# Two channels of a depthwise convolution in one full-width matmul, with the halo as a second set of rows

## The chip, the cores and the metric

The kernel runs on the 8 cores of one Trainium2 chip. Each core convolves all channels for itself and then makes its own 32 of the 256 output channels. The metric is the device time in microseconds (us) of the slowest core.

## What is computed

32 images of 256 channels and 56 x 56 pixels go through a depthwise 3 x 3 convolution, a normalisation over all pixels of a channel, a soft choice between four experts for each pixel, and a second normalisation with the input added back. What matters here is the first line:

```python
y = jax.lax.conv_general_dilated(x, dw_w, window_strides=(1, 1), padding=((1, 1), (1, 1)), feature_group_count=C,
                                 dimension_numbers=('NCHW', 'OIHW', 'NCHW'))
y = jax.nn.relu(_batchnorm(y, bn1_scale, bn1_bias))
...
expert_out = jnp.einsum('nchw,eoc->neohw', y, expert_w)
mixed = jnp.einsum('neohw,nehw->nohw', expert_out, weights)
out = jax.nn.relu(_batchnorm(mixed, bn2_scale, bn2_bias) + residual)
```

## The kernel before

An image is cut into 8 x 8 pixel patches, 7 x 7 of them. A channel then is 64 positions in a patch times 7 x 7 x 32 = 1568 columns (patch and image), and the convolution of one channel is a matrix of taps, from window positions to the 64 positions, times the columns. The window of a patch is 10 x 10, so 36 positions beyond the patch itself, the halo, come from the patch below, beside and diagonally. Channels are taken in 128 pairs (two channels that lie 128 apart).

**First stage, 128 pairs.** A buffer of the ring `x_ring` (four slots) holds for both channels of a pair, side by side in the columns, 128 rows: 64 of the patch (partitions 32 to 95), the row below (0 to 15), the corner and the columns beside (96 to 127). SP's queue loads the 64 rows (L338, `load_patch`) when `conv_done` says that the slot's last pair is through, and the edge of the picture (L329, L330). The rows below are copied from the patch, one column block on, by ACT for channel 0 (L590) and by POOL for channel 1 (L547); DVE copies the columns beside (L714). POOL's queue loads the corner straight from memory (L316, twice 18 KB), and ACT's queue the ends of the corner (L323, L324). All of these are awaited before TensorE's first matmul of the pair (the waits ahead of L456).

TensorE takes the columns in four quarters of 392. For each quarter it issues one matmul a channel, 128 rows by 64 columns of taps, to the PSUM partitions of that channel:

```python
for j in range(COLS // SUB):
    for h in range(2):
        done = nc.tensor.matmul(psum[p % 2][h * POS:(h + 1) * POS, j * BANK:j * BANK + SUB],
                                taps_at[:, block % 2, 2 * (p % BLOCK_PAIRS) + h, :],
                                x_ring[:, s, h, j * SUB:(j + 1) * SUB], start=True, stop=True)
```

ACT brings the result out of PSUM into a ring `stage` (L610), DVE takes its statistics (L752, L756), SP stores 1376 of the 1568 columns (L370), and POOL copies the last 192 columns to where they are kept in SBUF (L563, `kept_columns`). PSUM is in two halves, one for each of two pairs.

The matrices of taps are made on TensorE as well (`place_part`, L430): bf16 matmuls with 27 rows, on four row groups of the array in turn, place the taps of a block of 8 pairs in four parts of 16 matmuls. The parts of the next block stand behind four of a block's pairs (`PART_PAIRS`), and ACT copies each to `taps_at` (L604).

The order on every engine is the order of the program; there is no scheduler. `AHEAD = 2` sets how far the copies run ahead of the matmuls.

**Second stage, 99 units of 8 tiles.** The convolved pixels come back from memory, SP loading three units ahead; ACT normalises (L629), TensorE multiplies with the experts' weights (L490), and ACT and DVE choose and mix. In its first 32 units SP also writes the kept columns to memory in 16 flushes. **Tail.** After the second normalisation the input is added: seven of 16 pieces on TensorE (L510, L522, L523: full-width fp32 matmuls with the identity), the others on DVE.

Of the kernel before, what the change touches and what calls it, by code (L numbers as in the profile page):

```python
# [25 lines left out]
bf16 = mybir.dt.bfloat16  # L26
# [9 lines left out]
P = 128  # L36
# [14 lines left out]
X_SLOTS, STAGE_SLOTS = 4, 4  # L51
# [10 lines left out]
CORNER_FROM, CORNER_AT, CORNER_STEP = len(TOP) - 4, QUAD // 2, 4
UNUSED = (-1, -1)


WINDOW = [(r + SIDE, c) for r, c in TOP] + [UNUSED] * (QUAD - CORNER_AT) + BASE + [(r, c + SIDE) for r, c in SOURCE]
for _i, (_r, _c) in enumerate(TOP[CORNER_FROM:]):
    WINDOW[CORNER_AT + _i * CORNER_STEP] = (_r + SIDE, _c + SIDE)
LAST_ROW = slice(BELOW_AT, BELOW_AT + len(TOP), 2)
LAST_COL = slice(SOURCE.index((0, 0)), SOURCE.index((SIDE - 1, 0)) + 1)  # L70
BESIDE_LAST_COL = slice(BESIDE_AT + LAST_COL.start, BESIDE_AT + LAST_COL.stop)
CORNER_LAST_ROW = slice(WINDOW.index((SIDE, SIDE + 1)), QUAD, 2 * CORNER_STEP)
CORNER_LAST_COL = slice(WINDOW.index((SIDE, SIDE)), QUAD, CORNER_STEP)
LAST_COL_ROWS = [r for r, c in SOURCE[LAST_COL]] + [r for r, c in WINDOW[CORNER_LAST_COL]]
_USED = [w for w in WINDOW if w != UNUSED and max(w) < SIDE + HALO]
assert len(WINDOW) == P and BELOW_AT + len(TOP) == CORNER_AT and len(BASE) == POS
assert set(_USED) == {(r, c) for r in range(SIDE + HALO) for c in range(SIDE + HALO)} and len(_USED) == len(set(_USED))
assert WINDOW[LAST_ROW] == [(SIDE, c) for c in reversed(range(SIDE))] and all(c == 0 for r, c in SOURCE[LAST_COL])
assert WINDOW[CORNER_LAST_ROW] == [(SIDE, SIDE + 1), (SIDE, SIDE)] and all(c == SIDE for r, c in WINDOW[CORNER_LAST_COL])
# [4 lines left out]
PLACE = POS // ROW_GROUPS * P  # L84
BLOCK_PAIRS = 8
BLOCK_CH = 2 * BLOCK_PAIRS
BLOCKS = PAIRS // BLOCK_PAIRS
AT_ONCE = 16
PARTS = POS // AT_ONCE
OF_GROUP = AT_ONCE // ROW_GROUPS  # L90
PART_COLS = OF_GROUP * BLOCK_CH
AHEAD = 2
PART_PAIRS = [i for i in range(BLOCK_PAIRS) if i % 3][:PARTS]
PREPARE_AT = 4
KEPT = 192
KEPT_FIRST = 88
# [36 lines left out]
TAPS_SIZE = 2 * BLOCK_CH * POS  # L133
# [10 lines left out]
assert sum(BANK_TILES) == PIECE_TILES and max(BANK_TILES) * OWN <= BANK and PAIRS % FLUSHES == KEPT_FIRST % FLUSH_PAIRS == 0  # L144
assert TILE_FROM[-1] == ALL_TILES and SENT_TILES * P == POS * SENT


def build(nc, x, x_last_row, x_last_col, taps, term_masks, taps_place, bn1s, bn1b, proj, projT, projb, protoT, gamma,
# [8 lines left out]
    with ctx:  # L157
# [125 lines left out]
        below_copied_pool = sem("below_copied_by_pool")  # L283
        beside_copied = sem("beside_copied")
# [18 lines left out]
        HALO_LOADS, CORNER_LOADS = 16 * 4, 16 * 2  # L303

        def wait_cleared(engine, p):

            if p < X_SLOTS // 2:
                engine.wait_ge(cleared, p + 1)
            elif p < X_SLOTS:
                engine.wait_ge(cleared_pool, p + 1 - X_SLOTS // 2)  # L310

        def load_corner(queue, p):

            s = p % X_SLOTS
            for h in range(2):
                queue.dma_start(x_rows[CORNER_AT:QUAD:CORNER_STEP, s, h * GRID:(h + 1) * GRID - 1, 0:GRID_ROW - N],  # L316
                             x[p, CORNER_FROM:len(TOP), h].rearrange("o (y q) -> o y q", q=GRID_ROW)[:, 1:, N:]
                             ).then_inc(corner_in[s], 16)

        def load_corner_ends(queue, p):  # L320

            s, across = p % X_SLOTS, len(TOP) // 2
            queue.dma_start(x_ring[CORNER_LAST_ROW, s, :, DOWN:COLS - N], x_last_row[p, across - 2:across, :, N:]).then_inc(halo_in[s], 16)  # L323
            queue.dma_start(x_rows[CORNER_LAST_COL, s, :, GRID_ROW - N:], x_last_col[p, SIDE:]).then_inc(halo_in[s], 16)  # L324
# [623 lines left out]
```

## Time and profile before

| | |
|---|---|
| median of 3 runs | 1269.75 us (1267.3 to 1270.65) |
| the profiled execution | 1281.88 us |
| its span, on the slowest core (6) | 1280.1 us; the other cores 1256.1 to 1270.5 |
| busy, of that span | TensorE 1012.6 us, DVE 997.8, ACT 721.4, POOL 560.7 |
| moved by DMA | 345.44 MB, mean 270 GB/s |

The span goes from the first to the last instruction of a core. Busy time is the time in which at least one instruction of an engine ran; matmuls overlap, so that the mean length of one (566 ns on line 458) is more than the time from one to the next. An fp32 matmul has two records. A share of the whole span is a mean over two stages with different limits; the rows further down are therefore read by stage.

### The profile page before, as it was taken

The page shows a single profiled execution, that of the slowest core. Times are in us where ns is not written, and L with a number is a line of the kernel's source. Part 1 is how long each engine was busy: PE and PEld are TensorE (multiplying, and loading weights), DVE is VectorE, ACT ScalarE, POOL GpSimd, SP SyncE. Part 2 cuts the span into 40 slices and gives each one's busy share as a digit, 9 for nine tenths or more (in the row PEclk, how much of TensorE's full clock was granted, in tenths as well). Part 3 has the DMA queues.
Part 4 walks back from the last instruction along what each step waited for, and adds up shares of the span by engine and source line. Part 5 has one row for each costly group of instructions (what it writes and reads, how often), then busy time and mean ns, then how long its engine had stood idle before and what let it go on. Part 6 is the DMA issues. An engine that isn't in the chain of part 4 may idle for free.

```text
span 1280.1 us, 18192 instructions; the slowest of 8 cores (1256.1 to 1280.1 us)
## 1 busy us (share of the span) xinstructions
PE 1012.6 (79%) x6364; PEld 741.1 (58%) x6364; DVE 997.8 (78%) x2055; ACT 721.4 (56%) x756; POOL 560.7 (44%) x534
## 2 busy tenths in 40 slices
PE   3766666666666667667667999999999999999867
PEld 1322232232332223223327998999999999999834
DVE  6876877677777777777785777778888889989896
ACT  3555655555555555565555555556666666666535
POOL 6777877777878778787860000000000000000065
PEclk9888998888899888997998999999999999999989
DMA  6999999999999999999978798886666666667367
GB/s 177 324 309 318 321 317 302 308 298 311 311 307 308 299 309 314 311 317 303 330 275 241 234 265 248 258 271 220 223 223 224 224 223 224 225 222 242 117 232 307
DMA packets 110505, 345.44 MB, mean 270 GB/s; under 512 B 35728, under 2 KB 55376, under 8 KB 102224
## 3 DMA queue, kind: packets, MB, share of 16 engines
q1 hardware_dynamic: 97760, 338.66, 81.0%
q0 software_dynamic: 8192, 4.81, 1.8%
q10 hardware_dynamic: 4464, 0.83, 0.3%
q8 instruction: 51, 0.84, 0.3%
q14 instruction: 38, 0.31, 0.1%
HBM read 228.56 MB, written 115.61 MB: 269 GB/s over the span
## 4 chain that ended last, share of the span: by engine, by line
PE 45%; DMA 39%; DVE 5%; POOL 5%; ACT 3%; issue 3%; SPq 1%; ACTq 0%; POOLq 0%; DVEq 0%
PE psum L490 32%; DMA taps_x_kept_then_mixture<-in_x 31%; PE psum L458 11%; DMA n_conv_then_y_then_x_own<-conv_scratch 6%; POOL taps_x_kept_then_mixture L547 5%; ACT n_conv_then_y_then_x_own L610 1%; DMA taps_x_kept_then_mixture<-in_x_last_col 1%; ACT n_conv_then_y_then_x_own L629 1%; DVE taps_x_kept_then_mixture L866 1%; DVE psum L864 1%; DVE taps_x_kept_then_mixture L826 1%; PE psum L510 0%; PE psum L522 0%; DVE stats L800 0%; ACT taps_x_kept_then_mixture L590 0%
## 5 line engine op out<-in xcount | busy, mean ns | idle before, releaser
L458 PE MATMUL psum<-taps_x_kept_then_mixture 128*64 128x392 f32 x2048 | 427.2, 566 | 215.5 <-POOL taps_x_kept_then_mixture L547 122.5
L490 PE MATMUL psum<-xperts_projection_linear,n_conv_then_y_then_x_own 128*128 128x196 f32 x3136 | 525.7, 330 | 13.0 <-ACT n_conv_then_y_then_x_own L629 12.8
L490 PEld LDWEIGHTS psum<-xperts_projection_linear,n_conv_then_y_then_x_own 128*128 128x128 f32 x3136 | 520.8, 190 | 17.7 <-ACT n_conv_then_y_then_x_own L629 12.4
L458 PEld LDWEIGHTS psum<-taps_x_kept_then_mixture 128*64 128x64 f32 x2048 | 183.1, 155 | 422.0 <-issue 335.1
L547 POOL COPY taps_x_kept_then_mixture<-taps_x_kept_then_mixture 16x1344 f32<-16x1344 f32 x128 | 320.0, 2500 | 122.7 <-DMA taps_x_kept_then_mixture<-in_x 121.5
L714 DVE COPY taps_x_kept_then_mixture<-taps_x_kept_then_mixture 32x2688 f32<-32x2688 f32 x128 | 203.7, 1592 | 149.7 <-DMA taps_x_kept_then_mixture<-in_x 149.5
L590 ACT ACTIVATE taps_x_kept_then_mixture<-taps_x_kept_then_mixture 16x1344 f32<-16x1344 f32 x128 | 169.2, 1322 | 208.9 <-DMA taps_x_kept_then_mixture<-in_x 208.7
L752 DVE BATCH_NORM_STATS2 ept_and_stats_then_x_own<-n_conv_then_y_then_x_own 128x6 f32<-128x392 f32 x512 | 252.3, 555 | 11.5 <-ACT n_conv_then_y_then_x_own L610 7.6
L573 POOL TENSOR_TENSOR ept_and_stats_then_x_own<-ept_and_stats_then_x_own,affine 128x1568 f32<-128x1568 f32 (+2 forms) x5 | 14.2, 2862 | 559.6 <-DVE shift_rest L853 559.6
L629 ACT ACTIVATE n_conv_then_y_then_x_own<-n_conv_then_y_then_x_own,affine 128x1024 f32<-128x1024 f32 (+1 forms) x198 | 232.2, 1220 | 20.6 <-DMA n_conv_then_y_then_x_own<-conv_scratch 20.4
L610 ACT ACTIVATE n_conv_then_y_then_x_own<-psum 128x1568 f32<-128x1568 f32 x128 | 188.7, 1475 | 44.1 <-PE psum L458 37.5
L316 POOL DMA_DIRECT2D taps_x_kept_then_mixture<-in_x x256 | 153.0, 602 | 3.4 <-issue 3.4
L826 DVE TENSOR_TENSOR taps_x_kept_then_mixture<-psum,gates 128x1024 f32<-128x1024 f32 (+1 forms) x99 | 120.1, 1213 | 3.4
L643 ACT ACTIVATE exps<-distance_beyond_nearest,gamma_signs 128x32 f32<-128x32 f32 (+1 forms) x99 | 31.8, 321 | 155.9 <-DVE distance_beyond_nearest L818 155.9
L640 ACT ACTIVATE taps_x_kept_then_mixture<-psum 128x512 f32<-128x512 f32 (+1 forms) x99 | 58.5, 590 | 48.8 <-PE psum L490 48.8
L830 DVE TENSOR_TENSOR taps_x_kept_then_mixture<-taps_x_kept_then_mixture 128x512 f32<-128x512 f32 (+1 forms) x99 | 67.7, 684 | 3.0
L814 DVE TENSOR_REDUCE q_norm<-taps_x_kept_then_mixture 128x8 f32<-128x512 f32 (+1 forms) x99 | 66.3, 670 | 0.0
L812 DVE TENSOR_TENSOR distances<-psum,constant_of_distance 128x32 f32<-128x32 f32 (+1 forms) x99 | 18.9, 191 | 49.1 <-ACT taps_x_kept_then_mixture L640 47.7
L831 DVE TENSOR_TENSOR taps_x_kept_then_mixture<-taps_x_kept_then_mixture 128x256 f32<-128x256 f32 (+1 forms) x99 | 41.8, 422 | 3.4
L563 POOL COPY taps_x_kept_then_mixture<-n_conv_then_y_then_x_own 128x192 f32<-128x192 f32 x88 | 34.8, 395 | 13.3 <-ACT n_conv_then_y_then_x_own L610 8.1
L430 PEld LDWEIGHTS psum<-tap_terms,taps_x_kept_then_mixture 27*128 27x128 bf16 x1024 | 10.8, 92 | 50.4 <-issue 50.4
L604 ACT ACTIVATE taps_x_kept_then_mixture<-psum 128x256 f32<-128x256 f32 x60 | 23.1, 384 | 29.8 <-PE psum L430 28.6
(112 smaller groups left out, 426.2 us busy)
## 6 DMA issues: line engine op xcount, KB each, us to landing
taps_x_kept_then_mixture<-in_x SPq DMA_DIRECT2D x128, 784.0 KB, 13.8
conv_scratch<-n_conv_then_y_then_x_own SPq DMA_DIRECT2D x128, 688.0 KB, 13.7
n_conv_then_y_then_x_own<-conv_scratch SPq DMA_DIRECT2D x85, 1024.0 KB, 6.6
n_conv_then_y_then_x_own<-conv_of_last_columns SPq DMA_DIRECT2D x12, 1024.0 KB, 5.7
out<-taps_x_kept_then_mixture SPq DMA_DIRECT2D x15, 784.0 KB, 3.8
conv_of_last_columns<-taps_x_kept_then_mixture SPq DMA_DIRECT2D x11, 768.0 KB, 10.6
ept_and_stats_then_x_own<-in_x_own SPq DMA_DIRECT2D x7, 784.0 KB, 6.6
taps_x_kept_then_mixture<-in_x POOLq DMA_DIRECT2D x256, 18.0 KB, 6.5
```

What stands on the lines that cost most here:

```text
L316: queue.dma_start(x_rows[CORNER_AT:QUAD:CORNER_STEP, s, h * GRID:(h + 1) * GRID - 1, 0:GRID_ROW - N], x[p, CORNER_FROM:len(TOP), h].rearra ...
L458: done = nc.tensor.matmul(psum[p % 2][h * POS:(h + 1) * POS, j * BANK:j * BANK + SUB], taps_at[:, block % 2, 2 * (p % BLOCK_PAIRS) + h, :] ...
L490: done = nc.tensor.matmul(unit_psum(u)[:, t, 0:COLUMNS], y[:, u % CV_SLOTS, g, t * P:(t + 1) * P], weights[:, g, :], start=g == 0, stop=g ...
L547: nc.gpsimd.tensor_copy(x_ring[BELOW_AT:BELOW_AT + len(TOP), p % X_SLOTS, 1, 0:DOWN], x_ring[BASE_AT:BASE_AT + len(TOP), p % X_SLOTS, 1, G ...
L590: nc.scalar.activation(x_ring[BELOW_AT:BELOW_AT + len(TOP), p % X_SLOTS, 0, 0:DOWN], x_ring[BASE_AT:BASE_AT + len(TOP), p % X_SLOTS, 0, GR ...
L610: nc.scalar.activation(stage[:, p % STAGE_SLOTS].rearrange("p (j q) -> p j q", q=SUB), psum[p % 2][:, :].rearrange("p (j q) -> p j q", q=B ...
L629: nc.scalar.activation(here, here, ACT.Relu, bias=aff1[:, 1, g:g + 1], scale=aff1[:, 0, g:g + 1]).then_inc(y_ready, 1)
L714: nc.vector.tensor_copy(x_rows[BESIDE_AT:P, s, :, 0:GRID_ROW - N], x_rows[BASE_AT:BASE_AT + QUAD, s, :, N:]).then_inc(beside_copied, 1)
L752: done = nc.vector.bn_stats(st1[:, p % STAGE_SLOTS, 6 * j:6 * (j + 1)], stage[:, p % STAGE_SLOTS, j * SUB:(j + 1) * SUB])
L814: nc.vector.tensor_reduce(out=q_norm[:, 0:n], in_=squares[:, 0:n], axis=AX.X, op=ALU.add).then_inc(summed_q, 1)
L826: nc.vector.tensor_tensor(prod[:, 0:n], here[:, :, 0:EXPERT_COLS].rearrange("p t (e o) -> p t e o", e=E), gates[:, 0:n].unsqueeze(3).broad ...
L830: step(nc.vector.tensor_tensor(prod[:, 0:n, 0:E // 2], prod[:, 0:n, 0:E // 2], prod[:, 0:n, E // 2:], ALU.add))
```

## The change

- The 64 rows of a patch of **both** channels now fill all 128 partitions, row and channel in turn, in 1568 columns (`x_ring[:, s, 0]`). The halo is a second set of 128 rows in the same slot (`x_ring[:, s, 1]`): 64 below, 32 beside, 32 at the corner.
- A pair is still 8 matmuls over 392 columns, now of 128 rows by 128 columns of taps: four over the patch (`a = 0`, `start`), which wait for the patch alone, and four over the halo (`a = 1`, `stop`), added in PSUM, which wait for the copies and the edges.
- The rows below are one copy on ACT (64 rows, 1344 columns), those beside one on DVE (32 rows, 1344 columns) and a small one for the picture's edge from a buffer of its own (`edge`), and the corner one copy on POOL, which takes what DVE wrote. The two corner loads of 18 KB a pair are gone; one of 0.25 KB stays.
- Taps: blocks of 4 pairs in place of 8. A part places one channel of each pair of a block, with 92 matmuls of 4 columns, and ACT takes it out with three copies. 31 blocks with two parts each are placed inside the stage. The table `place` has 3330 columns for 2048.
- The ring has five slots. 160 columns are kept for 192, so SP stores 1408 a pair; a flush in the second stage has 640 KB for 768. The number of units stays 99.
- SP loads the edges behind its store; ACT's queue loads them for the first two pairs.

```diff
-X_SLOTS, STAGE_SLOTS = 4, 4
+X_SLOTS, STAGE_SLOTS = 5, 4
...
-BLOCK_PAIRS = 8
-BLOCK_CH = 2 * BLOCK_PAIRS
+BLOCK_PAIRS = 4
+BLOCK_CH = G * BLOCK_PAIRS
...
-PART_PAIRS = [i for i in range(BLOCK_PAIRS) if i % 3][:PARTS]
+PART_PAIRS = [1, 2]
...
-KEPT = 192
-KEPT_FIRST = 88
+OF_PATCH = POS // ROW_GROUPS
+OF_BOTTOM = HALO * SIDE // ROW_GROUPS
+OF_RIGHT = SIDE - HALO
+PLACED = OF_PATCH + OF_BOTTOM + OF_RIGHT
+def placed_by(group):
+    bottom = POS - HALO * SIDE + OF_BOTTOM * group
+    return ([(o, BASE) for o in range(OF_PATCH * group, OF_PATCH * (group + 1))]
+            + [(o, AROUND) for o in range(bottom, bottom + OF_BOTTOM)]
+            + [(SIDE * r + SIDE - HALO + group, AROUND) for r in range(OF_RIGHT) if group < HALO])
+PLACE = PLACED * P + 2
+KEPT = 160
+KEPT_FIRST = 80
...
-                sp.dma_start(x_ring[BASE_AT:BESIDE_AT, p % X_SLOTS], x[p]).then_inc(patch_in[p % X_SLOTS], 16)
+                sp.dma_start(x_ring[:, p % X_SLOTS, 0], x[p].rearrange("o h q -> (o h) q")).then_inc(patch_in[p % X_SLOTS], 16)
...
                     sp.wait_ge(conv_done, p + 1)
                     load_patch(p + X_SLOTS)
-                    load_last(sp, p + X_SLOTS)
                 sp.wait_ge(conv_kept, p + 1)
                 sp.dma_start(conv[p], stage[:, p % STAGE_SLOTS, 0:SENT]).then_inc(conv_out[p % STAGE_SLOTS], 16)
+                if p + X_SLOTS < PAIRS:
+                    load_last(sp, p + X_SLOTS)
...
+            def place_part(block, part, half):
+                for n in range(PLACED):
+                    for group in range(ROW_GROUPS):
+                        if n < len(placed_by(group)):
+                            rows, to = slice(32 * group, 32 * group + GROUP_ROWS), group * BANK + SUB + n * BLOCK_PAIRS
+                            at = 2 + n * P - part
+                            done = nc.tensor.matmul(psum[half][:, to:to + BLOCK_PAIRS],
+                                                    place[rows, at:at + P],
+                                                    tap_terms[rows, block * BLOCK_CH + part:(block + 1) * BLOCK_CH:G],
+                                                    start=True, stop=True)
...
-                pe.wait_ge(below_copied, p + 1)
-                pe.wait_ge(below_copied_pool, p + 1)
-                pe.wait_ge(beside_copied, p + 1)
-                pe.wait_ge(halo_in[s], HALO_LOADS * (p // X_SLOTS + 1))
-                pe.wait_ge(corner_in[s], CORNER_LOADS * (p // X_SLOTS + 1))
-                for j in range(COLS // SUB):
-                    for h in range(2):
-                        done = nc.tensor.matmul(psum[p % 2][h * POS:(h + 1) * POS, j * BANK:j * BANK + SUB],
-                                                taps_at[:, block % 2, 2 * (p % BLOCK_PAIRS) + h, :],
-                                                x_ring[:, s, h, j * SUB:(j + 1) * SUB], start=True, stop=True)
+                pe.wait_ge(patch_in[s], 16 * (p // X_SLOTS + 1))
+                for a in range(2):
+                    if a == 1:
+                        pe.wait_ge(below_copied, p + 1)
+                        pe.wait_ge(beside_copied, 2 * (p + 1))
+                        pe.wait_ge(corner_copied, p + 1)
+                        pe.wait_ge(halo_in[s], HALO_LOADS * (p // X_SLOTS + 1))
+                        pe.wait_ge(corner_in[s], 16 * (p // X_SLOTS + 1))
+                    for j in range(COLS // SUB):
+                        done = nc.tensor.matmul(psum[p % 2][:, j * BANK:j * BANK + SUB],
+                                                taps_at[:, block % 2, p % BLOCK_PAIRS, a].rearrange("p h o -> p (h o)"),
+                                                x_ring[:, s, a, j * SUB:(j + 1) * SUB], start=a == 0, stop=a == 1)
...
+            def copy_corner(p):
+                if p >= AHEAD + 1:
+                    pool.wait_ge(kept_copied, p - AHEAD)
+                pool.wait_ge(beside_copied, 2 * (p + 1))
+                nc.gpsimd.tensor_copy(x_ring[CORNER_AT:P, p % X_SLOTS, 1, 0:DOWN],
+                                      x_ring[BESIDE_AT:CORNER_AT, p % X_SLOTS, 1, GRID_ROW:]).then_inc(corner_copied, 1)
...
-                nc.vector.tensor_copy(x_rows[BESIDE_AT:P, s, :, 0:GRID_ROW - N],
-                                      x_rows[BASE_AT:BASE_AT + QUAD, s, :, N:]).then_inc(beside_copied, 1)
+                nc.vector.tensor_copy(x_rows[BESIDE_AT:CORNER_AT, s, GRID:, 0:GRID_ROW - N],
+                                      x_rows[0:QUAD, s, 0:GRID, N:]).then_inc(beside_copied, 1)
+                dve.wait_ge(edge_in[s], 16 * (p // X_SLOTS + 1))
+                nc.vector.tensor_copy(x_rows[BESIDE_AT:CORNER_AT, s, GRID:, GRID_ROW - N:],
+                                      edge[BESIDE_AT:CORNER_AT, s]).then_inc(beside_copied, 1)
```

How this stands on TensorE, for pairs 1 and 2 with the part behind each, before (64x392 is a matmul of 64 columns of taps over 392 data columns, the names in brackets are the semaphores that the row waits for):

```order
L458 MATMUL psum<-taps_x_kept_then_mixture 64x392 [waits halo_loaded1,beside_copied,corner_loaded1,below_copied_by_pool,below_copied]
L458 MATMUL psum<-taps_x_kept_then_mixture 64x392 x7
L430 MATMUL psum<-tap_terms,taps_x_kept_then_mixture 128x16 x16
L458 MATMUL psum<-taps_x_kept_then_mixture 64x392 [waits beside_copied,halo_loaded2,below_copied_by_pool,corner_loaded2,below_copied,conv_kept]
L458 MATMUL psum<-taps_x_kept_then_mixture 64x392 x7
L430 MATMUL psum<-tap_terms,taps_x_kept_then_mixture 128x16 x16
```

and the same two pairs now:

```order
L488 MATMUL psum<-taps_x_kept_then_mixture 128x392 [waits patch_loaded1]
L488 MATMUL psum<-taps_x_kept_then_mixture 128x392 x3
L488 MATMUL psum<-taps_x_kept_then_mixture 128x392 [waits halo_loaded1,corner_copied,corner_loaded1,beside_copied,below_copied]
L488 MATMUL psum<-taps_x_kept_then_mixture 128x392 x3
L459 MATMUL psum<-tap_terms,taps_x_kept_then_mixture 128x4 x92
L488 MATMUL psum<-taps_x_kept_then_mixture 128x392 [waits patch_loaded2,conv_kept]
L488 MATMUL psum<-taps_x_kept_then_mixture 128x392 x3
L488 MATMUL psum<-taps_x_kept_then_mixture 128x392 [waits halo_loaded2,corner_copied,corner_loaded2,beside_copied,below_copied]
L488 MATMUL psum<-taps_x_kept_then_mixture 128x392 x3
L459 MATMUL psum<-tap_terms,taps_x_kept_then_mixture 128x4 x92
```

The eight matmuls of a pair stay eight but are twice as wide, the waits for copies moved behind the first four, and a part grew from 16 rows to 92. On SP's queue, for pair 0, before:

```order
L338 DMA taps_x_kept_then_mixture<-in_x 64x3136 [waits conv_done]
L329 DMA taps_x_kept_then_mixture<-in_x_last_row 8x2x224
L330 DMA taps_x_kept_then_mixture<-in_x_last_col 8x14x32
L370 DMA conv_scratch<-_then_conv_then_y_then_x_own 128x1376 [waits conv_kept]
L338 DMA taps_x_kept_then_mixture<-in_x 64x3136 [waits conv_done]
```

and now:

```order
L366 DMA taps_x_kept_then_mixture<-in_x 128x1568 [waits conv_done]
L395 DMA conv_scratch<-_then_conv_then_y_then_x_own 128x1408 [waits conv_kept]
L354 DMA taps_x_kept_then_mixture<-in_x_last_row 12x224
L354 DMA taps_x_kept_then_mixture<-in_x_last_row 4x224
L355 DMA taps_x_kept_then_mixture<-in_x_last_col 16x224
L357 DMA taps_x_kept_then_mixture<-in_x_last_row 4x192
L366 DMA taps_x_kept_then_mixture<-in_x 128x1568 [waits conv_done]
```

The patch goes to 128 rows in place of 64, the store moved ahead of the edge loads, and those are four in place of two.

## Rows read from the trace of the kernel before

**Rows 1.** The page, busy tenths and GB/s in 40 slices of 32 us.

```profile
PE   3766666666666667667667999999999999999867
...
DMA  6999999999999999999978798886666666667367
GB/s 177 324 309 318 321 317 302 308 298 311 311 307 308 299 309 314 311 317 303 330 275 241 234 265 248 258 271 220 223 223 224 224 223 224 225 222 242 117 232 307
```

**Rows 2.** Line 458 on core 6, then core 4: duration in ns, first and last start.

```profile
L458 PE MATMUL psum<-taps_x_kept_then_mixture x2048: 492/493/916, 20.2 to 666.4; 128*64 128x392 f32 x187
...
L458 PE MATMUL psum<-taps_x_kept_then_mixture x2048: 492/493/916, 20.4 to 654.5; 128*64 128x392 f32 x187
...
core 4: 1259.2 us, clock 0.941
```

**Rows 3.** The chain that ended last: start us, us, what.

```profile
20.18 8.42 PE psum L458 x32
...
300.35 12.34 DMA taps_x_kept_then_mixture<-in_x
...
312.81 2.62 POOL taps_x_kept_then_mixture L547
...
315.63 4.55 PE psum L458 x16
...
320.44 12.62 DMA taps_x_kept_then_mixture<-in_x
```

**Rows 4.** Timeline of PE: start us, us, line, operation, how many records.

```profile
11.72 0.66 PE L430 MATMUL psum<-tap_terms,taps_x_kept_then_mixture 27*128 27x16 bf16 x64 [11.72 <-DVE tap_terms L707]
...
28.53 0.26 PE L430 MATMUL psum<-tap_terms,taps_x_kept_then_mixture 27*128 27x16 bf16 x16
28.87 2.85 PE L458 MATMUL psum<-taps_x_kept_then_mixture 128*64 128x392 f32 x16
```

**Rows 5.** Windows: length, busy us of each engine, PEclk, DMA share, GB/s.

```profile
100.00:600.00 500.00, 335.28 (x2342) 147.42 (x2338) 367.96 (x583) 284.86 (x243) 392.58 (x389) 0.90 0.96 309
668.00:845.00 177.00, 161.20 (x940) 156.49 (x940) 125.46 (x338) 98.91 (x125) 0.35 (x1) 0.97 0.84 252
845.00:1180.00 335.00, 334.94 (x2020) 334.74 (x2020) 290.66 (x741) 201.00 (x254) 0.00 (x0) 1.00 0.68 226
```

**Rows 6.** The chain again, full-width fp32 matmuls of second stage and tail.

```profile
845.09 340.05 PE psum L490 x2048
...
1265.23 0.65 PE psum L522 x2
...
1267.67 2.64 PE psum L510 x8
```

**Rows 7.** Groups by line and shape: busy us, mean ns, idle before.

```profile
L547 POOL COPY taps_x_kept_then_mixture<-taps_x_kept_then_mixture 16x1344 f32<-16x1344 f32 x128 | 320.0, 2500 | 122.7 <-DMA taps_x_kept_then_mixture<-in_x 121.5
...
L714 DVE COPY taps_x_kept_then_mixture<-taps_x_kept_then_mixture 32x2688 f32<-32x2688 f32 x128 | 203.7, 1592 | 149.7 <-DMA taps_x_kept_then_mixture<-in_x 149.5
L610 ACT ACTIVATE n_conv_then_y_then_x_own<-psum 128x1568 f32<-128x1568 f32 x128 | 188.7, 1475 | 44.1 <-PE psum L458 37.5 <-issue 2.8
...
L590 ACT ACTIVATE taps_x_kept_then_mixture<-taps_x_kept_then_mixture 16x1344 f32<-16x1344 f32 x128 | 169.2, 1322 | 208.9 <-DMA taps_x_kept_then_mixture<-in_x 208.7
...
L563 POOL COPY taps_x_kept_then_mixture<-n_conv_then_y_then_x_own 128x192 f32<-128x192 f32 x88 | 34.8, 395 | 13.3 <-ACT n_conv_then_y_then_x_own L610 8.1
...
L604 ACT ACTIVATE taps_x_kept_then_mixture<-psum 128x256 f32<-128x256 f32 x60 | 23.1, 384 | 29.8 <-PE psum L430 28.6 <-issue 0.8
```

**Rows 8.** Page and DMA view: records of engines, packets of a queue, issues to landing (us).

```profile
PE 1012.6 (79%) x6364; PEld 741.1 (58%) x6364; DVE 997.8 (78%) x2055; ACT 721.4 (56%) x756; POOL 560.7 (44%) x534
...
q8 instruction: 51, 0.84, 0.3%
...
taps_x_kept_then_mixture<-in_x SPq DMA_DIRECT2D x128, 784.0 KB, 13.8
...
term_of_partition<-in_term_masks SPq DMA_DIRECT2D x1, 1.5 KB, 1.7
```

More of the change, by code:

```diff
@@ L62 @@
[L62 to L76, printed above, removed]
+BASE = CORNER + LEFT + TOP + INNER
+BELOW = [(r + SIDE, c) for r, c in BASE[:QUAD]]
+BESIDE = [(r, c + SIDE) for r, c in BASE[:QUAD // G]]
@@ new lines, with rows_of @@
+AROUND = BELOW + BESIDE + [(r + SIDE, c) for r, c in BESIDE]
+BELOW_ROWS, BESIDE_AT, CORNER_AT = 2 * QUAD, 2 * QUAD, 3 * QUAD
+def rows_of(first, count):
+    return slice(G * first, G * (first + count))
+ACROSS = SIDE - HALO
+LAST_ROWS = [(slice(0, ACROSS), rows_of(AROUND.index((SIDE, SIDE - 1)), ACROSS)),
+             (slice(ACROSS, SIDE), rows_of(AROUND.index((SIDE, 1)), HALO))]
+CORNER_LAST_ROW = rows_of(AROUND.index((SIDE, SIDE + 1)), HALO)
+BESIDE_LAST_COL = rows_of(AROUND.index((0, SIDE)), SIDE)
@@ L77 @@
+LAST_CORNER = rows_of(AROUND.index((SIDE, SIDE)), 1)
+LAST_COL_ROWS = list(range(SIDE)) + [SIDE]
+_USED = BASE + [w for w in AROUND if max(w) < SIDE + HALO]
+assert len(BASE) == len(AROUND) == POS and len(CORNER + LEFT) == QUAD // G
 assert set(_USED) == {(r, c) for r in range(SIDE + HALO) for c in range(SIDE + HALO)} and len(_USED) == len(set(_USED))
-assert WINDOW[LAST_ROW] == [(SIDE, c) for c in reversed(range(SIDE))] and all(c == 0 for r, c in SOURCE[LAST_COL])
-assert WINDOW[CORNER_LAST_ROW] == [(SIDE, SIDE + 1), (SIDE, SIDE)] and all(c == SIDE for r, c in WINDOW[CORNER_LAST_COL])
+assert [w for _, rows in LAST_ROWS for w in AROUND[rows.start // G:rows.stop // G]] == [(SIDE, c) for c in reversed(range(SIDE))]
@@ L81 @@
+assert AROUND[CORNER_LAST_ROW.start // G:CORNER_LAST_ROW.stop // G] == [(SIDE, SIDE + 1), (SIDE, SIDE)]
+assert AROUND[BESIDE_LAST_COL.start // G:BESIDE_LAST_COL.stop // G] == [(r, SIDE) for r in range(SIDE)]
 TERMS = 3
@@ L131 @@
 TERM_AT = 32
-TAPS_SIZE = 2 * BLOCK_CH * POS
+TAPS_SIZE = 2 * BLOCK_PAIRS * 2 * G * POS
 X_SIZE = X_SLOTS * 2 * COLS
@@ L423, in _ @@
             pe.wait_ge(terms_ready, 1)
[L425 to L431 removed]
+            def place_part(block, part, half):
[8 more added lines that the diff above has]
+                                                    start=True, stop=True)
                 return done
             for part in range(PARTS):
[L435 to L440 removed]
+                place_part(0, part, part).then_inc(placed, 1)
+            pe.wait_ge(placed_act, PART_COPIES)
+            pe.wait_ge(placed_dve, PART_COPIES)
             for p in range(PAIRS):
@@ L598, in _ @@
                     act.wait_ge(placed, 1)
-                    for part in range(PARTS // 2):
-                        nc.scalar.activation(part_places(0, part), part_psum(0, part * PART_COLS), ACT.Copy).then_inc(placed_act, 1)
+                    copy_part(by_act, 0, 0, 0, placed_act)
             for p in range(PAIRS):
@@ L870, in places @@
 def places():
[L872 to L878 removed]
+    at = np.zeros((P, PLACE), np.float32)
+    for group in range(ROW_GROUPS):
+        for n, (o, window) in enumerate(placed_by(group)):
+            for t in range(TAPS):
+                w = (o // SIDE + t // 3, o % SIDE + t % 3)
+                if w in window:
+                    for term in range(TERMS):
+                        at[32 * group + term * TAPS + t, 2 + n * P + G * window.index(w)] = 1.0
     return at.astype(mybir.dt.np(bf16))
```

154 lines of the change are left out of this document (71 added, 83 removed).

## Prediction

> **What bounds the kernel now.** I read the busy slices first. [rows 1] In the first half (32 us a slice) the DMA engines stand at 9 tenths in almost every slice and TensorE at 6 or 7; in the second half TensorE is at 9. So there are two long stages with different limits, and the change touches the first: 128 pairs of channels are convolved there. On core 6 its matmuls (line 458) run from 20.2 us to about 666.9 (last start 666.4 plus half a us), which is 646.7 / 128 = 5.05 us a pair; on core 4 from 20.4 to 655.0. [rows 2]
>
> The chain of waits says what those 5.05 us are. It repeats one loop: a patch load of some 12.5 us, the POOL copy of 2.62, the matmuls of the pair, and the next load. [rows 3] Load issued at 300.35, next one at 320.44: 20.1 us for a ring of four buffers, again 5 us a pair. The chain names line 458 with 4.55 us, but the work of a pair is shorter: 2.85 us, as the PE timeline shows for pairs that run back to back. [rows 4] Over 100 to 600 us the DMA share is 0.96 at 309 GB/s while TensorE is busy 335 of 500 us. [rows 5] So the first stage is paced by transfers, with TensorE idle a third of the time. In the second stage, 845 to 1185 us, one unbroken run of 2048 matmul records takes 340 us at a granted clock of 1.00: TensorE is the limit there. [rows 5, 6]
>
> **The matmuls.** Before, a pair is 8 matmuls of 128 rows by 64 columns, one for each channel and quarter; the two channels go to the two halves of the array and overlap. The page counts two records for a matmul (128 x 8 x 2 = 2048), so 16 records take 2.85 us. [rows 4] Now a pair is 8 matmuls of 128 by 128 columns over the same 392 data columns: four over the patch rows, four over the halo rows, added in PSUM. Nothing is left to run beside them, for each fills the array. What does a full-width fp32 matmul cost? The tail of this kernel has them: 4 matmuls of 416, 384, 384 and 384 columns (mean 392; 8 records) take 2.64 us, and one of 384 takes 0.65. [rows 6] That is 0.66 us for 392 columns, twice the 0.36 of a narrow one (2.85 / 8). The second stage agrees: 340.05 / 2048 = 0.166 us a record for 196 columns, so 0.332 for 392. A pair becomes 8 x 0.66 = **5.28 us**, 128 of them 676 us. That alone is more than the 646.7 us that the stage takes today with all its waits.
>
> **The placed taps.** Before, 60 parts inside the stage issued 16 small bf16 matmuls each. Now blocks have 4 pairs, so there are 31 x 2 = 62 parts of 92 matmuls (20 for each of the four row groups, and 6 more for two of them). They stand behind the pair's matmuls, ahead of the signal and of the next pair. No row shows 92. Sixteen take 0.26 us and 64 take 0.66, so one more costs (0.66 - 0.26) / 48 = 8.3 ns; 92 give 0.26 + 76 x 0.0083 = 0.89, and 0.08 lie between a part and the next pair. [rows 4] I take 0.97 us, 62 x 0.97 = **60 us**. Ends: 0.26 a part if only the moved columns count (92 x 4 is no more than 64 x 16; 16 us in all), and 92/16 x 0.26 = 1.5 if a small matmul always costs what it does in a part of 16 (93 us). I choose by the 64, because it is the longest run.
> The Trainium skill (TensorE: Matmul & The Clock Gate, "Wait — 56ns, not 53.3ns?") puts a floor of about 25 ns between the starts of small matmuls. By that a part would be 92 x 25 ns = 2.3 us and the sum some 82 us larger; the run of 64 disagrees, with four row groups in turn.
>
> **Start.** Taps now come before patch 0 and are 833 KB for 512, while DVE clears 224 columns a row where it cleared 3136. The first half of pair 0 needs only its patch. I take 16 us for the first pair (between 12 and today's 20), and 3 us more because the first two pairs took 8.42 us where 5.7 would be usual. [rows 3, 4]
>
> **What hides.** Per pair a patch (784 KB), 704 KB of results for 688, and about 31 KB of edges for 70: 1519 KB for 1542. At today's 309 GB/s that is 5.03 us, under the new 5.28 + 60/128 = 5.75, so the 16 KB more per pair costs nothing while TensorE paces; were it to stop pacing, 128 x 16 KB at 309 GB/s is 7 us. A fifth buffer lets a patch be asked for five pairs ahead: 13.8 us to land [rows 8], at most 2.0 on DVE, 2.5 on POOL [rows 7], 18.3 us against 4 x 5.75 + 2.64 = 25.6 until the halo half of that pair needs them. SP now stores before it loads the edges, four issues instead of two; they are needed three pairs later. ACT has 1.48 + 1.32 and a half of three small copies of at most 0.38 each; POOL 2.50 + 0.40 and one issue for two; DVE its statistics, one copy of 1344 columns a row (between half of 1.59 and all of it) and a small one: each under 5 us. [rows 7] Rows don't count there, columns do: 128 rows of 192 columns take POOL 0.40 us, 16 rows of 1344 take 2.50. Where a copy waits for another it is DVE, then POOL (the corner comes from what DVE wrote); that chain has the 7 us of slack above.
>
> **Second stage.** 16 flushes of 640 KB for 768. They lie in 668 to 845 us, where TensorE is busy 161 of 177 us [rows 5]; at most these 16 us could come back, for a sixth less flush I take 3.
>
> **Sum.** 16 + 3 + 676 + 60 = 755 us for the end of the first stage, 88 later than on core 6. Against the profiled execution: 1281.9 + 88 - 3 = 1367. That execution lies 12 us over the median of the runs, and its slowest core is late in the stage that transfers pace (666.9 for 655.0 on core 4); with TensorE pacing, cores should end it together. From the end of line 458 to the end core 4 needs 1259.2 - 655.0 = 604 us and core 6 613; with 607, 755 + 607 - 3 and 1.8 outside the span are 1361. I forecast **1360 us**, slower by 7%. Its own range is 1318 to 1402: the ends of a part (-44 and +33), the start (-4 and +4), and on the high side some waits of TensorE for late patches.
>
> **Rivals.**
> *Transfers pace on, and faster.* If a full-width matmul cost no more than a narrow one, a pair would be 2.85 + 0.47 = 3.3 us on TensorE, the ring of five would end the latency loop of 20 us for four, and the bytes would decide: 1519 KB at the best slice of 330 GB/s [rows 1] are 4.7 us, 602 us for the stage, 45 less than now: 1225. It decides from the point where one matmul falls below (5.05 - 0.47) / 8 = 0.57 us. For it: idle TensorE and full DMA engines. Against it: 0.65 and 0.66 in three places. [rows 6] 4%; 2% more for ending near 0.57, no difference.
> *TensorE's instructions don't arrive.* A part issues 184 instructions in under a us. Queue q8 brought 51 packets of 0.84 MB in all, for the 2 x 6364 PE records: some 250 to a packet. [rows 8] If every part ran dry and waited for a packet, at 1.7 us (the landing of the smallest load [rows 8]) this adds 62 x 1.7 = 105: 1465. Against it: the 64 placements at the start, 128 instructions, ran through at 0.66 us. 5%.
> *The clock is not granted.* The first stage had 0.90, the run of matmuls in the second 1.00, the 2.4 GHz level throughout, with all eight cores in it. [rows 5] If dense matmuls in the first stage were held at 0.90, 676 / 0.90 adds 75: 1435. 3%.
> The Trainium skill (TensorE: Matmul & The Clock Gate, Part 1) says that dense matmuls on three cores of a die bring it to 13/16 of the clock. By that 676 us would be 832; here the second stage's 1.00 disagrees.
>
> **Chances.** The forecast's case has 86%, the rivals the rest. About 0.3% (4 us) is what a measurement of this kernel can tell from no change: faster 4%, within it 2%, slower 94%. I leave the range at 1318 to 1402, which holds some 80%; the rest goes to the rivals and to a part outside its ends.
>
> **What will show it.** Right: 16 records of the new matmul line in about 5.3 us; TensorE near 9 tenths through the first stage with the clock at 1.0; DMA share down to some 0.85 there; the chain one unbroken run of matmuls; the first stage ending near 755 us on all cores. Wrong: a pair in under 4.6 us; parts of 92 over 1.6 us; TensorE idle for POOL, DVE or a patch between pairs; a granted clock that stays at 0.9.

## The result, and the profile after the change

The changed kernel takes 1367.94 us (median of 4 runs) against 1270.2 us: a ratio of 1.0784, interval 1.0737 to 1.0831, so slower by 98 us. The forecast was 1360 us. The profiled execution took 1366.5 us, and its slowest core, core 1, has a span of 1364.5.

The page, with the answers to [rows 1] and [rows 8] (slices of 34 us):

```profile
PE 1316.8 (97%) x11228; PEld 988.0 (72%) x11228; DVE 959.8 (70%) x2186; ACT 720.2 (53%) x883; POOL 315.9 (23%) x412
...
PE   5999999999999999999999799999999999999957
...
PEclk9999999999999999999999799999999999999979
DMA  8888888888888888888886588888666666666457
...
q8 instruction: 89, 1.46, 0.5%
```

TensorE, at 6 or 7 tenths in the first stage before, is at 9 almost from end to end. The DMA engines went the other way there, from 9 tenths to 8. The windows, where the first is the heart of the first stage and the others answer to the second and third of [rows 5] (length, busy us of each engine, PEclk, DMA share, GB/s):

```profile
100.00:700.00 600.00, 600.00 (x6442) 353.45 (x6442) 370.55 (x728) 301.87 (x361) 221.17 (x312) 1.00 0.86 271
745.00:925.00 180.00, 169.10 (x946) 160.99 (x945) 126.58 (x339) 101.95 (x125) 2.25 (x4) 0.95 0.79 238
925.00:1260.00 335.00, 335.00 (x2022) 335.00 (x2021) 290.37 (x741) 200.84 (x253) 0.00 (x0) 1.00 0.68 226
```

In the first stage TensorE is busy 600 of 600 us, at a granted clock of 1.00 (the 2.4 GHz level); the other seven cores show the same over this stretch. The last window, in the second stage, has the same 335 us, 1.00, 0.68 and 226 GB/s as before: nothing changed there. The matmuls of the convolution on core 1, as in [rows 2] (duration in ns, first and last start):

```profile
L488 PE MATMUL psum<-taps_x_kept_then_mixture x2048: 492/492/993, 15.6 to 755.7; 128*128 128x392 f32 x187
```

They end at about 756.2 us (the last start plus the half us that a record lasts), where line 458 ended at 666.9 on core 6 and 655.0 on core 4. The chain of waits, as in [rows 3] (start us, us, what):

```profile
15.61 12.56 PE psum L488 x32
...
306.73 5.46 PE psum L488 x16
312.19 0.84 PE psum L459 x92
313.03 16.00 PE psum L488 x48
329.03 0.84 PE psum L459 x92
```

The loop of patch load, POOL copy and matmuls is gone from it; matmuls and placed taps alternate without a gap. Three pairs in a row take 16.00 us, 5.33 each. Who waits between 100 and 700 us shows that no patch and no copy holds it up (the view of waits: us in all, times, longest):

```profile
POOL taps_x_kept_then_mixture L582 <- DVE taps_x_kept_then_mixture L756: 282.1, 104, 3.0
...
ACT n_conv_then_y_then_x_own L650 <- PE psum L488: 126.7, 52, 2.6
```

ACT waits for TensorE, and no row there has TensorE's matmuls waiting for anyone. The landing of a patch, the time from its issue to its last byte, fell from 13.8 us [rows 8] to 7.1 (DMA issues: times, KB, median us to landing):

```profile
taps_x_kept_then_mixture<-in_x SPq DMA_DIRECT2D x128, 784.0 KB, 7.1
```

POOL's copy, as in [rows 7] (busy us, mean ns, idle before):

```profile
L582 POOL COPY taps_x_kept_then_mixture<-taps_x_kept_then_mixture 32x1344 f32<-32x1344 f32 x128 | 166.1, 1298 | 354.2 <-DVE taps_x_kept_then_mixture L756 354.2
```

POOL's copy of the same 1344 columns now takes 1.30 us where it took 2.50, on twice the rows. That was not foreseen; POOL has the time either way. Run 8 gives the reason.

### The profile page after: what moved, and what is told of

Same layout as the page of the kernel before. It is cut to its first block, busy times and chain, and to the rows that moved or that the text cites. A ratio compares the mean times of both kernels' runs of the same rounds, so it can differ in the third digit from the quotient of the medians.

```text
span 1364.5 us, 28083 instructions; the slowest of 8 cores (1356.6 to 1364.5 us)
## 1 busy us (share of the span) xinstructions
PE 1316.8 (97%) x11228; PEld 988.0 (72%) x11228; DVE 959.8 (70%) x2186; ACT 720.2 (53%) x883; POOL 315.9 (23%) x412
## 4 chain that ended last, share of the span: by engine, by line
PE 90%; DVE 5%; DMA 3%; ACT 1%; issue 1%; SPq 0%; ACTq 0%; DVEq 0%
PE psum L488 50%; PE psum L520 35%; PE psum L459 4%; DMA n_conv_then_y_then_x_own<-conv_scratch 2%; DVE taps_x_kept_then_mixture L908 1%; DVE psum L906 1%; DMA taps_x_kept_then_mixture<-in_x 1%; DVE taps_x_kept_then_mixture L868 1%; PE psum L540 0%; PE psum L552 0%; DVE stats L842 0%; ACT n_conv_then_y_then_x_own L667 0%; DVE taps_x_kept_then_mixture L872 0%; DVE q_norm L856 0%; DVE taps_x_kept_then_mixture L904 0%
## 5 line engine op out<-in xcount | busy, mean ns | idle before, releaser
L488 PE MATMUL psum<-taps_x_kept_then_mixture 128*128 128x392 f32 x2048 | 692.7, 496 | 4.6 <-ACT taps_x_kept_then_mixture L632 4.6
L488 PEld LDWEIGHTS psum<-taps_x_kept_then_mixture 128*128 128x128 f32 x2048 | 384.8, 190 | 274.3 <-ACT taps_x_kept_then_mixture L632 4.7
L582 POOL COPY taps_x_kept_then_mixture<-taps_x_kept_then_mixture 32x1344 f32<-32x1344 f32 x128 | 166.1, 1298 | 354.2 <-DVE taps_x_kept_then_mixture L756 354.2
L628 ACT ACTIVATE taps_x_kept_then_mixture<-taps_x_kept_then_mixture 64x1344 f32<-64x1344 f32 x128 | 168.4, 1315 | 0.0
L632 ACT ACTIVATE taps_x_kept_then_mixture<-psum 128x256 f32<-128x256 f32 x189 | 40.7, 288 | 204.7 <-PE psum L459 204.7
L753 DVE COPY taps_x_kept_then_mixture<-taps_x_kept_then_mixture 32x1344 f32<-32x1344 f32 x128 | 121.7, 951 | 7.8 <-DMA taps_x_kept_then_mixture<-in_x 4.0
L459 PEld LDWEIGHTS psum<-tap_terms,taps_x_kept_then_mixture 27*128 27x128 bf16 x5888 | 52.6, 92 | 43.8 <-issue 34.6
L347 POOL DMA_DIRECT2D taps_x_kept_then_mixture<-in_x_last_col x128 | 66.5, 520 | 14.6 <-issue 0.7
L459 PE MATMUL psum<-tap_terms,taps_x_kept_then_mixture 27*128 27x4 bf16 x5888 | 58.0, 164 | 9.2 <-DMA taps_x_kept_then_mixture<-in_taps_place 9.2
L756 DVE COPY taps_x_kept_then_mixture<-taps_x_kept_then_mixture 32x224 f32<-32x224 f32 x128 | 48.3, 377 | 8.1 <-DMA taps_x_kept_then_mixture<-in_x_last_col 4.1
```

Of the source, the lines that this page charges most:

```text
L347: queue.dma_start(x_ring[LAST_CORNER, s, 1, COLS - N:], x_last_col[p, SIDE].rearrange("(h y) n -> h y n", h=G)[:, GRID - 1]).then_inc(corn ...
L459: done = nc.tensor.matmul(psum[half][:, to:to + BLOCK_PAIRS], place[rows, at:at + P], tap_terms[rows, block * BLOCK_CH + part:(block + 1) ...
L488: done = nc.tensor.matmul(psum[p % 2][:, j * BANK:j * BANK + SUB], taps_at[:, block % 2, p % BLOCK_PAIRS, a].rearrange("p h o -> p (h o)") ...
L582: nc.gpsimd.tensor_copy(x_ring[CORNER_AT:P, p % X_SLOTS, 1, 0:DOWN], x_ring[BESIDE_AT:CORNER_AT, p % X_SLOTS, 1, GRID_ROW:]).then_inc(corn ...
L628: nc.scalar.activation(x_ring[0:BELOW_ROWS, p % X_SLOTS, 1, 0:DOWN], x_ring[0:BELOW_ROWS, p % X_SLOTS, 0, GRID_ROW:], ACT.Copy).then_inc(b ...
L753: nc.vector.tensor_copy(x_rows[BESIDE_AT:CORNER_AT, s, GRID:, 0:GRID_ROW - N], x_rows[0:QUAD, s, 0:GRID, N:]).then_inc(beside_copied, 1)
```

## The experiments

The theory is that of the prediction: a pair costs TensorE 8 x 0.66 us because 392 columns of data pass the full-width array eight times, the placed taps come on top, and everything else hides. The rivals were that transfers pace the stage, that the change in the width of a matmul (or its taps) costs and not the number of passes, that parts cost far less or more, and that the ring and the kept columns matter.

**1. Fewer passes, with everything else of the change.** Three of the four halo matmuls of a pair go, so that part of the convolution is left out; copies, edges, loads and stores stay.

```diff
-                    for j in range(COLS // SUB):
+                    for j in range(3 * a, COLS // SUB):
...
-                                                x_ring[:, s, a, j * SUB:(j + 1) * SUB], start=a == 0, stop=a == 1)
+                                                x_ring[:, s, a, j * SUB:(j + 1) * SUB], start=a == 0, stop=a == 1 or j < 3)
```

> The changed kernel with three of the four halo matmuls of each pair left out (the halo is added in the last quarter of the columns alone), all transfers, copies and waits kept. If TensorE's matmuls pace the first stage, a pair falls from 8 x 0.667 + 0.46 = 5.79 us to 5 x 0.667 + 0.46 = 3.79 on TensorE, and something else paces: the end lies between 1368 - 128 x 2.0 = 1112 us (TensorE still the limit) and about 1270 (1519 KB a pair at the 309 GB/s of the kernel before, 5.03 us a pair). If the transfers or the copies of the new layout pace it, the time stays near 1368.

Measured: 1246.53 us, ratio 0.9811 (0.9789 to 0.9833) against the kernel before. The window from 100 to 600 us (columns as above):

```profile
100.00:600.00 500.00, 420.28 (x5611) 232.25 (x5609) 357.45 (x702) 303.82 (x351) 208.16 (x301) 0.96 0.99 318
```

The landing of a patch, from the DMA issues:

```profile
taps_x_kept_then_mixture<-in_x SPq DMA_DIRECT2D x128, 784.0 KB, 17.5
```

Two rows of the view of waits, over the same stretch:

```profile
DVE taps_x_kept_then_mixture L756 <- DMA taps_x_kept_then_mixture<-in_x_last_col: 115.3, 97, 2.5
ACT taps_x_kept_then_mixture L628 <- DMA taps_x_kept_then_mixture<-in_x: 102.6, 78, 2.9
```

With five matmuls a pair TensorE has idle time again, the DMA engines stand at 0.99, the copies wait for loads, and a patch takes 17.5 us to land. The matmuls run from 16.0 to 638.4 us: 622.4 / 128 = 4.86 us a pair. This is about the floor that transfers set for the new layout, and it lies under the 5.8 us that the whole change takes. So 121 us of the change's time go with three passes of eight. With 1% of the DMA engines' time left in this run, the new layout could give little more than these 2%, even if its matmuls were cheaper still (an estimate).

**2. No parts inside the stage.** The taps of blocks 1 to 31 are not placed: the convolution uses the wrong taps there, and all else is the change.

```diff
-                if part_with(p):
-                    done = place_part(*part_with(p), p % 2)
```

> The changed kernel with the 62 parts of 92 small matmuls left out of the stage (the copies out of PSUM stay and bring stale taps). If they lie on TensorE's path at the 0.91 us that the trace shows between two pairs, the end comes 62 x 0.91 = 56 us earlier, 1312. If TensorE's instructions arrive late because of them, it gains more, over 90 us (1280 or less). If they hide beside transfers, it stays within 10 us of 1368.

Measured: 1303.26 us, ratio 1.0262 (1.0235 to 1.0289), 64.7 us under the change. The chain over 295 to 350 us is one piece:

```profile
294.76 55.30 PE psum L488 x168
```

And the matmuls of line 488 on core 2 (first and last start):

```profile
L488 PE MATMUL psum<-taps_x_kept_then_mixture x2048: 492/492/992, 15.4 to 691.9; 128*128 128x392 f32 x187
```

A record takes 55.30 / 168 = 0.329 us, so a pair 5.27 and 128 pairs 674 us; the stage runs 676.5. The change's stage is 755.7 - 15.6 = 740.1, so a part costs (740.1 - 676.5) / 62 = 1.03 us. Its rows in the chain show where: 0.84 for the 92 matmuls themselves, and 0.19 more in the pair behind it (5.46 for 5.27). The time that was expected, 1312 us, left out that second piece. Even without any part the kernel is slower than before: the eight passes decide the sign without them.

**3. The same passes at half the width.** Each matmul of the change by 128 columns of taps becomes two of 64 columns, to the two halves of PSUM, as the kernel before had them; twice the instructions, the same data passed.

```diff
-                        done = nc.tensor.matmul(psum[p % 2][:, j * BANK:j * BANK + SUB],
-                                                taps_at[:, block % 2, p % BLOCK_PAIRS, a].rearrange("p h o -> p (h o)"),
-                                                x_ring[:, s, a, j * SUB:(j + 1) * SUB], start=a == 0, stop=a == 1)
+                        for h in range(G):
+                            done = nc.tensor.matmul(psum[p % 2][h * POS:(h + 1) * POS, j * BANK:j * BANK + SUB],
+                                                    taps_at[:, block % 2, p % BLOCK_PAIRS, a, h, :],
+                                                    x_ring[:, s, a, j * SUB:(j + 1) * SUB], start=a == 0, stop=a == 1)
```

> The changed kernel with each matmul of 128 columns split in two of 64 that go to the two halves of the array, 16 a pair in place of 8. If what costs is the number of passes of columns through the array, two halves run beside each other and a pair stays at 5.33 us: 1364 to 1380. If the width of 128 itself is dear, two narrow ones are cheaper: under 1340. If narrow ones don't run beside each other, a pair takes 10.6 us: over 2000.

Measured: 1367.44 us, ratio 1.0761 (1.0733 to 1.0788). The chain:

```profile
306.12 5.42 PE psum L489 x32
311.53 0.84 PE psum L459 x92
312.37 15.95 PE psum L489 x96
```

5.42 us a pair for 5.46, 15.95 for 16.00: two halves side by side cost what one full-width matmul does. Width is not the price; the number of passes through both halves is.

**4. The kernel before with each matmul issued twice.** This doubles the passes in the old layout and nothing else; the output is the same.

```diff
-                for j in range(COLS // SUB):
+                for j in [j for j in range(COLS // SUB) for _ in range(2)]:
```

> The kernel before with each of its 64-column matmuls issued twice (the second writes the same result again), nothing else changed: 16 narrow matmuls a pair, the array passes of the changed kernel without its layout, buffers and loads. If the passes make the change slow, a pair takes 16 x 0.333 = 5.33 us and 0.17 for the parts, 5.5 on TensorE, 704 us for the stage: 1325 to 1345, up to 1360 if waits add to it. If layout and transfers make it slow, the added 2.7 us find TensorE's idle time (2.0 us a pair) and the end comes within 20 us of 1270.

Measured: 1337.3 us, ratio 1.053 (1.0504 to 1.0556). Its window from 100 to 600 us:

```profile
100.00:600.00 500.00, 496.28 (x3610) 253.12 (x3608) 404.31 (x547) 255.12 (x226) 267.36 (x364) 1.00 0.97 288
```

A piece of its chain:

```profile
303.32 10.76 PE psum L458 x64
314.08 0.19 PE psum L430 x16
314.27 0.08 issue
314.35 5.49 PE psum L458 x32
```

The old layout becomes bound by TensorE as well. One pair takes 5.49 us behind a part and two take 10.76, so the second takes 5.27: the very price of a pair of the change. The 60 parts of 16 cost about 0.5 us each (0.19 or 0.20 for the part, 0.08 behind it, and 0.22 in the next pair), so 60 x (5.49 + 0.28) + 68 x 5.27 = 704.6; the stage runs from 20.2 to 725.7, 705.5 us. Doubling the passes of the old layout thus costs 67 of the change's 98 us. The other 31 are, within the noise, the change's dearer parts (62 x 1.03 = 64 us for 60 x 0.5 = 30) less its earlier start (15.6 us for 20.2).

The DMA share in this window is 0.97 (0.86 to 0.97 on the eight cores), no lower than the 0.96 before, and yet TensorE paces. So a high share alone does not tell that transfers pace. The landing of a patch does tell the two apart, 8.6 us here for 13.8 before:

```profile
taps_x_kept_then_mixture<-in_x SPq DMA_DIRECT2D x128, 784.0 KB, 8.6
```

**5. Four buffers in the change.**

```diff
-X_SLOTS, STAGE_SLOTS = 5, 4
+X_SLOTS, STAGE_SLOTS = 4, 4
```

> The changed kernel with four patch buffers in place of five. A patch lands 7.1 us after its issue and its copies take 0.95 + 0.38 on DVE and 1.30 on POOL, some 10 us; with four buffers it is asked for 4 pairs of 5.8 us ahead. If TensorE paces the stage, nothing changes: 1368 within 6. If the fifth buffer is what keeps TensorE fed, waits for POOL or the patch come back: over 1380.

Measured: 1369.92 us, ratio 1.0787 (1.0749 to 1.0826): the change's own. The fifth buffer does nothing while TensorE paces.

**6. Four buffers and 192 kept columns in the change.**

```diff
-X_SLOTS, STAGE_SLOTS = 5, 4
+X_SLOTS, STAGE_SLOTS = 4, 4
...
-KEPT = 160
-KEPT_FIRST = 80
+KEPT = 192
+KEPT_FIRST = 88
```

> The changed kernel with four patch buffers and 192 kept columns, as before, so that SP stores 688 KB a pair in place of 704 and a flush has 768 KB in place of 640. If TensorE paces the first stage, its end stays at 755 us within 3, and only the second stage's waits differ, by 0 to 5 us: 1366 to 1376. If the stored bytes counted, the first stage would gain up to 128 x 16 KB at 270 GB/s, 7.8 us: 1360 or less.

Measured: 1370.32 us, ratio 1.0785 (1.0761 to 1.0809), again the change's own, with line 488 ending at 756.6 on core 3. Fewer bytes in the stage and larger flushes after it make no difference that can be measured; the 3 us that the prediction put down for the flushes are below that.

**7. Five buffers and 160 kept columns in the kernel before.**

```diff
-X_SLOTS, STAGE_SLOTS = 4, 4
+X_SLOTS, STAGE_SLOTS = 5, 4
...
-KEPT = 192
-KEPT_FIRST = 88
+KEPT = 160
+KEPT_FIRST = 80
```

> The kernel before with five patch buffers in place of four and, to make room, 160 kept columns. If its first stage is paced by the loop of one patch (20.1 us from load to load, four pairs), five buffers give 4.0 us a pair until the bytes stop it at 4.8: 1230 to 1245. If the bytes pace it already (1558 KB a pair at the 318 GB/s that the run without most halo matmuls reached are 5.02 us), it ends within 8 us of 1270, or later by up to 7 for the 16 KB more that are stored.

Measured: 1280.03 us, ratio 1.0064 (1.0018 to 1.0111). The window from 100 to 600 us:

```profile
100.00:600.00 500.00, 335.48 (x2344) 148.36 (x2342) 371.35 (x588) 290.76 (x244) 393.84 (x393) 0.90 0.96 316
```

The landing of a patch:

```profile
taps_x_kept_then_mixture<-in_x SPq DMA_DIRECT2D x128, 784.0 KB, 18.4
```

A piece of the chain:

```profile
304.60 19.92 DMA taps_x_kept_then_mixture<-in_x
```

A patch is asked for earlier and lands later, 18.4 us for 13.8; TensorE is as idle as before (335 of 500 us). So what looked like a loop of latencies in the chain of [rows 3] was the queue of bytes, and a fifth place in the ring only lengthens the line. The 0.64% are 8 us, with an interval of 2 to 14. Some 2.5 us of them are a later start: the first matmul of line 458 starts at 22.1 to 23.5 us on the eight cores, and at 19.4 to 20.8 in the kernel before. What is left fits the 7 us at which the prediction put the 16 KB more per pair in the case that transfers pace, but does not settle them.

**8. POOL's copy behind DVE's in the kernel before.**

```diff
                 pool.wait_ge(patch_in[p % X_SLOTS], 16 * (p // X_SLOTS + 1))
+                pool.wait_ge(beside_copied, p + 1)
```

> The kernel before with one more wait: POOL's copy of the rows below starts when DVE's copy beside is done, where both started with the patch. POOL's copy took 2.50 us for 1344 columns there, and 1.30 for 1344 columns of twice the rows in the changed kernel, where it follows DVE. If POOL stands still while DVE copies, it now takes about 1.3 us and ends at 1.59 + 1.3 = 2.9 us after the patch instead of 2.6, with the time within 6 us of 1270. If 16 rows cost POOL more than 32 for their place, it still takes 2.5, ends 1.5 us later, and the time grows by 128 x 1.5 / 4 = 48 us at most.

Measured: 1269.88 us, ratio 1.0008 (0.9967 to 1.0048). The group of POOL's copy (busy us, mean ns, idle before):

```profile
L548 POOL COPY taps_x_kept_then_mixture<-taps_x_kept_then_mixture 16x1344 f32<-16x1344 f32 x128 | 167.8, 1311 | 251.9 <-DVE taps_x_kept_then_mixture L715 250.8
```

The same copy takes 1.31 us in the mean once DVE's copy is over, and 2.50 beside it [rows 7]. Single records say it more sharply (start us, us, what). First the kernel before:

```profile
302.86 1.55 DVE L714 COPY taps_x_kept_then_mixture<-taps_x_kept_then_mixture 32x2688 f32<-32x2688 f32 x1 [0.88 <-DMA taps_x_kept_then_mixture<-in_x]
...
302.95 2.61 POOL L547 COPY taps_x_kept_then_mixture<-taps_x_kept_then_mixture 16x1344 f32<-16x1344 f32 x1 [0.62 <-DMA taps_x_kept_then_mixture<-in_x]
```

And this run:

```profile
300.82 1.55 DVE L715 COPY taps_x_kept_then_mixture<-taps_x_kept_then_mixture 32x2688 f32<-32x2688 f32 x1 [0.68 <-DMA taps_x_kept_then_mixture<-in_x]
...
302.53 1.29 POOL L548 COPY taps_x_kept_then_mixture<-taps_x_kept_then_mixture 16x1344 f32<-16x1344 f32 x1 [1.74 <-DVE taps_x_kept_then_mixture L715]
```

So side by side POOL's copy loses 1.3 us, nearly all the time that DVE's copy still runs. When it begins after DVE's, it ends only 0.3 us later (3.0 us after DVE's start for 2.7), and the kernel's time stays.

## Why the prediction was right, step by step

**What bounds the kernel now: right, with one reading to mend.** Transfers paced the first stage: run 7 gave the ring more room and gained nothing. Of the two signs that the prediction read, the DMA share of 0.96 does not carry the reading, since run 4 has 0.97 with TensorE as the pace; the idle third of TensorE says what did not pace the stage, and runs 1 and 7 show that the bytes did. And the prediction described the 5 us as a loop of latencies for four buffers and said, in its first rival, that five would end that loop. Run 7 shows there was no such loop to end. This touched the rival alone, not the sum.

**The matmuls: right.** Forecast 0.66 us each and 676 us; measured 0.659 (two records of 0.329) and 674, from run 2. The step rested on reading the price of a full-width matmul from the tail and the second stage [rows 6], and not scaling the 0.36 of a narrow one, which looks half as dear only because two run at once in the two halves (run 4's 5.27 for 16 of them are 0.33 each; the 0.36 were of a pair behind a part). Runs 3 and 4 show the mechanism: both layouts cost 5.27 us for the same passes. The change needs twice as many because a pass holds both channels' rows, and a row of one channel adds nothing to the outputs of the other: at least half of the taps that the array holds are zero.

**The placed taps: the mechanism right, the size off.** 0.97 us a part and 60 us; measured 1.03 and 64. The 92 matmuls were cheaper than put (0.84 for 0.89), but behind them stands more than the 0.08 us of the row before: the pair after a part takes 0.19 longer. That part of the price hid in [rows 4], since the 2.85 of a pair there was already that of a pair behind a part. The run of 64 was the right row to choose by: 0.84 / 92 is 9.1 ns a matmul, and both ends (16 and 93 us) are out. The Trainium skill (TensorE: Matmul & The Clock Gate, "Wait — 56ns, not 53.3ns?") has a floor of about 25 ns between starts; by it a part would be 2.3 us, an estimate from the page's figure. The 9.1 ns here, where four row groups take turns, lie well under it.

**Start: right.** The first matmul on core 1 starts at 15.6 us (forecast 16); the first two pairs take 12.56, which is 2.0 more than two of 5.27 (forecast 3).

**The stage's sum:** 15.6 + 2.0 + 674.6 + 63.9 = 756.1 against the forecast 755. That it came within 1 us is partly luck: the parts were 4 us dearer than forecast, the start and the matmuls 3 us cheaper. All cores end the stage together, as forecast: the last matmul of line 488 ends between 754.5 and 756.2 us, where line 458 ended between 646.5 and 666.9.

**What hides: right.** DMA share 0.86 at 271 GB/s on core 1, 0.82 to 0.89 on the eight cores (forecast some 0.85), a patch lands in 7.1 us, and no wait of TensorE shows between 100 and 700 us. POOL's 2.50 was wrong and harmless: the prediction took it for the price of 1344 columns, and run 8 shows half of it to be the wait beside DVE.

**Second stage and rest: right in kind, off by 4 us.** From the end of line 488 to the end of core 1 there are 608.3 us, where the prediction had 607 - 3. The 3 us for smaller flushes could not be seen (run 6); the rest is within the spread of cores (604 and 613 before). With the 2.0 us by which that execution is longer than its span, the sum is 756.2 + 608.3 + 2.0 = 1366.5, against the forecast 755 + 604 + 1.8. So of the 8 us between forecast and median, 4 are here, 1 in the stage, and the rest lies in the runs and in rounding 1361 down.

**The rivals.** Transfers as the pace: run 1 made TensorE cheap and got 1246.5 us, a gain, though 24 us and not 45, because 318 GB/s are to be had and not 330 throughout. The rival fails on the price of a pass alone. Instructions that don't arrive: queue q8 brought 89 packets for 51, and TensorE's matmuls still stand end to end. The price that the prediction gave this rival was misread: 1.7 us is the landing of a load of 1.5 KB, but not of the smallest, for one of 0.2 KB took 2.5 in the same trace. A clock not granted: 1.00 for 600 us on all eight cores. By the Trainium skill (TensorE: Matmul & The Clock Gate, Part 1) dense matmuls on three or more cores of a die run at 13/16 of the clock; the stage would then have been 156 us longer, an estimate from the page's figure. The 1.00 of this trace disagrees.

**The range.** Its lower end does not follow from its terms: 1360 - 44 - 4 is 1312, not 1318. Nothing hung on it.

## What to carry to other kernels

A layout is priced in passes of data through the whole array, not in matmuls or in their width (runs 3 and 4): before packing two problems into one wide matmul, count the zeros in the taps, and take the price of a wide one from a row where it runs alone. Idle time of an engine off the bound is a budget, here 165 of 500 us [rows 5]: a change that spends twice the engine's time has to be held against that budget first, because past it the saved copies and loads are worth nothing. The idle time read so is too small, since the granted clock was 0.90 in that stretch: at the 1.00 of run 4 a pair of the kernel before would need 5.27 / 2 for its matmuls and some 0.23 for its share of the parts, 2.87 of its 5.05 us, so that 2.2 us a pair were free and not 1.7 (an estimate). And a chain that goes round through a load of many microseconds is no proof of latency, nor is a high DMA share a proof of the opposite: look at how long a load takes to land, and at whether another buffer shortens the stage or, as in run 7, only the landing grows.

## What the runs showed of the hardware that was not expected

- POOL's copy of 1344 columns takes 1.30 to 1.31 us when DVE's copy is over, whether it has 32 rows (the change) or 16 (run 8). With 16 rows it takes 2.61 beside a copy of DVE of 1.55 us. DVE's statistics beside it do not slow it: in run 8 they run from 302.40 to 304.37 us, and POOL's copy of 1.29 us starts at 302.53. The Trainium skill (SBUF — State Buffer, "Who interferes with whom") says that DVE and POOL share a pair of ports under an exclusive lock; the 1.3 us that POOL loses agree.
- A part of small matmuls costs the fp32 matmuls behind it 0.19 us in the change (5.46 for 5.27) and 0.22 in run 4 (5.49 for 5.27), beyond the time of its own records. What takes that time no run separates.
